# Rows scattered by expert as batches are routed, and LN2 kept in expert order, in a MinGRU and top-1 MoE kernel

## The edit

Routing is done in five units (batches 0-1, 2-3, 4-5, 6, 7). Each expert owns a region in DRAM, and as soon as a unit has its ranks and scores, GpSimd scatters its normalized rows there, 32 scatters in all. A row has 130 columns: 128 of x, the score and the token's number. Three tables list 8, 8 and 23 tiles of 128 rows; SyncE reads expert and row numbers from them and loads the tile and its w1 from DRAM by plain DMAs. TensorE computes the centred sum and the logits in one accumulation of x and h against a 136-column matrix, in place of the addition, the transposes and the logit matmuls. The inverse deviations of both layernorms are computed on VectorE by nine small instructions (an integer first guess and two steps) in place of the power on GpSimd and of ScalarE's square root. Residual and second layernorm are done per pair of tiles in expert order, and GpSimd scatters the finished rows to the output, 36 scatters; rows without a token have a number out of bounds. The main part has 36 tiles in place of 40; up to 3 more are done in a conditional part. VectorE's waits and counts on its own chain of instructions are cut from the diff below, as are most waits, the rest of the table and the conditional part.

```diff
-G = 2
-BG = B // G
-TG = BG * TB
-NG = TG * P
...
+UNITS = [[0, 1], [2, 3], [4, 5], [6], [7]]
+UNIT_OF = [u for u, batches in enumerate(UNITS) for _ in batches]
+TABLE_UNIT = [1, 2, 4]
+DONE = [0, 8, 16]
+MAIN = 36
+REST = (N + E * (P - 1)) // P - MAIN
+LISTED = [8, 8, MAIN + REST - 16]
+PAIRS = MAIN // 2
+QUADS = [(q, q + 2) for q in range(0, PAIRS - 2, 2)] + [(PAIRS - 2, PAIRS - 1), (PAIRS - 1, PAIRS)]
+REG = N + P
+SPARE = E * REG
+SPARE_TILES = MAIN + REST - N // P
+ROWS = SPARE + SPARE_TILES * P
+W = C + 2
+NO_TOKEN = 65535
...
-    x1_dram = [nc.dram_tensor(f"x1_rows_{g}", (NG, C), f32).ap() for g in range(G)]
-    o_dram = [nc.dram_tensor(f"expert_out_rows_{g}", (SG * P, C), f32).ap() for g in range(G)]
+    ENG = mybir.EngineType
+    xs_dram = nc.dram_tensor("rows_by_expert", (ROWS, W), f32).ap()
...
+            def load_pairs(q, n):
+                r = round_of(2 * q)
+                e = experts_of(ENG.SP, 2 * q, 2 * n)
+                for j in range(n):
+                    if q + j >= W1_RING:
+                        sp.wait_ge(up_done, q + j - W1_RING + 1)
+                    for i in range(2):
+                        sp.dma_start(w1x[:, (q + j) % W1_RING, i, :],
+                                     w1_rows[bass.ds(e[2 * j + i] * P, P), :]).then_inc(w1_done[q + j], 16)
+                row = rows_of(ENG.SP, 2 * q, 2 * n)
+                if 2 * q == DONE[r]:
+                    sp.wait_ge(scattered[r], 16 * TB * (B // 2 if r == 0 else 2))
+                    if r == 2:
+                        sp.wait_ge(filled, 16 * E)
+                for j in range(n):
+                    for i in range(2):
+                        sp.dma_start(xg[:, 2 * (q + j) + i, :],
+                                     xs_dram[bass.ds(row[2 * j + i], P), :]).then_inc(xg_done[q + j], 16)
+            sp.wait_ge(blank_stored, 16)
+            for r in range(3):
+                if r == 2:
+                    sp.wait_ge(fill_done, 1)
+                    for e0 in range(0, E, 4):
+                        at = load_values(ENG.SP, fill[0:1, e0:e0 + 4], SPARE - P, "an expert has at most N rows of its REG")
+                        for i in range(4):
+                            sp.dma_start(xs_dram[bass.ds(at[i], P), :], blank[:, :]).then_inc(filled, 16)
+                sp.wait_ge(table_done, r + 1)
+                last = PAIRS if r == 2 else DONE[r + 1] // 2
+                for q in range(DONE[r] // 2, last, 2):
+                    load_pairs(q, 2)
...
+            def x_part(s):
+                if s == 0:
+                    pe.wait_ge(center_ready, 2)
+                    pe.wait_ge(x1_done, s - 1)
+                    nc.tensor.matmul(s_ps[:, TB * (s % 2) + j, 0:C + E], xT[:, s * S + j * P:s * S + (j + 1) * P], center[:, :],
+                                     start=(j % 2 == 0), stop=False, skip_group_check=True)
+            def h_part(s):
+                pe.wait_ge(h_done, s + 1)
+                for j in range(TB):
+                    last = nc.tensor.matmul(s_ps[:, TB * (s % 2) + j, 0:C + E], h[:, s % RING4, j * P:(j + 1) * P], center[:, :],
+                                            start=False, stop=True, skip_group_check=True)
...
+            x_part(0)
+            gates(1)
+            h_part(0)
+            x_part(1)
+            gates(2)
+            h_part(1)
+            gates(3)
+            rank(0)
+            for s in range(2, B):
+                x_part(s)
+                h_part(s)
+                if s + 2 < B:
+                    gates(s + 2)
+                if s in (3, 5):
+                    rank(UNIT_OF[s])
+            rank(3)
+            rank(4)
...
             def normalize(s):
-                if s < BG:
-                    act.wait_ge(rstd_done, s + 1)
-                else:
-                    act.wait_ge(nmr_late, (s - BG) // 2 + 1)
-                for t in range(s * TB, TB // 2 if s == 0 else (s + 1) * TB):
-                    last = nc.scalar.activation(x1[:, t, :], x1[:, t, :], ACT.Identity, bias=nmr[:, t:t + 1], scale=rstd[:, t:t + 1])
+                act.wait_ge(rstd_done, s + 1)
+                for j in range(TB):
+                    t = s * TB + j
+                    last = nc.scalar.activation(rows[:, t, 0:C], s_ps[:, TB * (s % 2) + j, 0:C], ACT.Copy, scale=rstd[:, t:t + 1])
                 last.then_inc(x1_done, 1)
...
+            def scatter_rows(u):
+                r = [u <= t for t in TABLE_UNIT].index(True)
+                pool.wait_ge(slot_done, u + 1)
+                pool.wait_ge(score_done, u + 1)
+                for s in UNITS[u]:
+                    pool.wait_ge(x1_done, s + 1)
+                    for t in range(s * TB, (s + 1) * TB):
+                        nc.gpsimd.indirect_dma_start(out=xs_dram, out_offset=bass.IndirectOffsetOnAxis(ap=slot[:, t:t + 1], axis=0),
+                                                     in_=rows[:, t, :], in_offset=None).then_inc(scattered[r], 16)
+            def scatter_outputs(i, done_sem):
+                nc.gpsimd.indirect_dma_start(out=out_d, out_offset=bass.IndirectOffsetOnAxis(ap=token_of(i), axis=0),
+                                             in_=y[:, i, :], in_offset=None, bounds_check=N - 1, oob_is_err=False).then_inc(done_sem, 16)
+            pool.wait_ge(marks_ready, 1)
+            for u in range(len(UNITS)):
+                scatter_rows(u)
+            for i in range(MAIN):
+                pool.wait_ge(y_done, i + 1)
+                scatter_outputs(i, out_stored)
...
+            def after_tokens(s):
+                u = UNIT_OF[s]
+                nt = TB * len(UNITS[u])
+                whole = UNITS[u][-1] == s
+                ts, us = tiles(s), unit_tiles(u)
+                logits = s_ps[:, TB * (s % 2):TB * (s % 2) + TB, C:C + E]
+                dve.wait_ge(stok_done, s + 1)
                 for j in range(TB):
+                    nc.vector.bn_stats(st1[:, s % 2, j, :], s_ps[:, TB * (s % 2) + j, 0:C])
+                nc.vector.reduce_max(mx[:, ts], logits, AX.X)
                 for j in range(TB):
+                    nc.vector.bn_aggr(mv[:, s % 2, j, :], st1[:, s % 2, j, :])
+                nc.vector.tensor_tensor(gap[:, ts, :], logits, over(mx[:, ts], E), ALU.subtract).then_inc(gap_done, 1)
+                n = TB
+                X, Y0, A, BB, Y1, A2, W2_, T = (rs[:, i, 0:n] for i in range(8))
+                nc.vector.tensor_scalar(X, mv[:, s % 2, :, 1], LN_EPS, -RS_ALPHA, ALU.add, ALU.mult)
+                if whole:
+                    dve.wait_ge(gap_done, s + 1)
+                    nc.vector.scalar_tensor_tensor(out=key[:, 0:nt, :], in0=gap[:, us, :], scalar=0.0,
+                                                   in1=cf[:, CF_DESC:CF_DESC + nt * E].rearrange("p (t e) -> p t e", e=E),
+                                                   op0=ALU.is_equal, op1=ALU.mult)
+                nc.vector.tensor_scalar(Y0.bitcast(i32), X.bitcast(i32), -0.5, RS_GUESS, ALU.mult, ALU.add)
+                if whole:
+                    nc.vector.reduce_max(kmx[:, 0:nt], key[:, 0:nt, :], AX.X)
+                nc.vector.tensor_tensor(A, Y0, Y0, ALU.mult)
+                if whole:
+                    if u == 0:
+                        dve.wait_ge(preset, 4)
+                    nc.vector.tensor_tensor(by_tile(oh[u][:, :, 1:]), key[:, 0:nt, :], over(kmx[:, 0:nt], E), ALU.is_equal)
+                nc.vector.tensor_tensor(BB, A, X, ALU.mult)
+                if whole:
+                    reset = reset8 if nt == 2 * TB else reset4
+                    nc.vector.tensor_tensor_scan(incl[u][:, :, :].rearrange("p e t -> p (e t)"), reset[:, :, :].rearrange("p e t -> p (e t)"),
+                                                 oh[u][:, :, :].rearrange("p e t -> p (e t)"), 0.0, ALU.mult, ALU.add).then_inc(incl_done, 1)
+                nc.vector.scalar_tensor_tensor(out=Y1, in0=BB, scalar=RS_STEP, in1=Y0, op0=ALU.add, op1=ALU.mult)
+                nc.vector.tensor_tensor(A2, Y1, Y1, ALU.mult)
+                nc.vector.tensor_tensor(W2_, A2, X, ALU.mult)
+                nc.vector.scalar_tensor_tensor(out=T, in0=W2_, scalar=RS_P, in1=W2_, op0=ALU.add, op1=ALU.mult)
+                nc.vector.scalar_tensor_tensor(out=rstd[:, ts], in0=T, scalar=RS_Q, in1=Y1, op0=ALU.add, op1=ALU.mult).then_inc(rstd_done, 1)
+            def slots(u):
+                nt = TB * len(UNITS[u])
+                us = unit_tiles(u)
+                dve.wait_ge(rstd_done, UNITS[u][-1] + 1)
+                nc.vector.tensor_tensor(sgap[:, us, :], gap[:, us, :], over(rstd[:, us], E), ALU.mult).then_inc(sgap_done, 1)
+                dve.wait_ge(rank_done, u + 1)
+                nc.vector.tensor_tensor(rsel[:, :, 0:nt], route_ps[:, RANK:RANK + E * nt].rearrange("p (e t) -> p e t", t=nt),
+                                        oh[u][:, :, 1:], ALU.mult)
+                if u + 1 < len(UNITS):
+                    nc.vector.tensor_copy(oh[u + 1][:, :, 0], incl[u][:, :, nt])
```

(222 more changed lines are left out.)

949 lines of the change are left out of this document (334 added, 615 removed).

## The program it belongs to

```python
# x: (8, 512, 128) f32
k = x @ Wz.T + bz;  pre = x @ Wh.T + bh
h[t] = sigmoid(-k[t]) * h[t-1] + sigmoid(k[t]) * g(pre[t])   # h[-1] = 0.5, computed in logs; g(v) = v+0.5 if v>=0 else sigmoid(v)
x = layernorm(x + h)                                          # over the 128 channels
# MoE with 8 experts, top 1, per token
logits = (x @ w_red) @ normalized(wg).T;  gates = softmax(logits)
e = argmax(gates);  score = max(gates)
o = (gelu(x @ W1[e] + b1[e]) @ W2[e] + b2[e]) * score         # 128 -> 256 -> 128
x = layernorm(x + o)
```

## Baseline

| what | us |
|---|---|
| median of 3 timed runs | 141.18 (140.0 to 141.53) |
| span of the profiled execution | 138.1 |
| busy: TensorE matmul / weight load | 83.2 / 67.8 |
| busy: VectorE | 93.4 |
| busy: ScalarE | 79.5 |
| busy: GpSimd | 89.2 |

### Its profile

The page is one execution under the profiler, slowest core; times in us unless marked ns, Lnnn a source line. Parts: engine busy times, 40 slices in busy tenths (PEclk is TensorE's granted clock), DMA queues, the critical chain, the costliest instruction groups (busy, mean ns, idle before and its releaser), DMA issues.

```text
span 138.1 us, 2276 instructions
## 1 busy us (share of the span) xinstructions
PE 83.2 (60%) x530; PEld 67.8 (49%) x530; DVE 93.4 (68%) x369; ACT 79.5 (58%) x209; POOL 89.2 (65%) x100
## 2 busy tenths in 40 slices
PE   0899996197696991959999999999800000000000
PEld 0345656125254891959999999999700000000000
DVE  1269998995999968882667846543269578664562
ACT  4159672973547547575766866776685650550540
POOL 3034359632788798888777777777778777877700
PEclk9999996555868655589999999999995555555555
DMA  4999993063112120728544354554442445244334
GB/s 120 284 314 349 337 297 107 0 204 104 38 38 59 38 57 19 177 48 229 126 113 113 107 147 97 135 99 141 110 136 57 129 120 133 75 112 116 109 81 114
DMA packets 20653, 17.93 MB, mean 130 GB/s; under 512 B 2192, under 2 KB 17568, under 8 KB 20640
## 3 DMA queue, kind: packets, MB, share of 16 engines
q1 hardware_dynamic: 18336, 13.06, 31.7%
q0 software_dynamic: 2304, 4.72, 14.5%
HBM read 10.56 MB, written 7.21 MB: 129 GB/s over the span
## 4 chain that ended last, share of the span: by engine, by line
POOL 37%; DVE 26%; issue 14%; PE 14%; DMA 4%; ACT 1%; POOLq 1%; SPq 0%; DVEq 0%
POOL og L680 21%; POOL xg L666 17%; DVE h L759 6%; DVE zcand L752 3%; PE bank L334 3%; PE bank L403 3%; DVE st L769 3%; DVE cand L746 2%; DVE sT L766 2%; DMA og<-expert_out_rows,slot 2%; DMA xT<-xT_dram 2%; PE bank L324 2%; PE bank L312 1%; PE bank L313 1%; PE bank L421 1%
## 5 line engine op out<-in xcount | busy, mean ns | idle before, releaser
L666 POOL DMA_INDIRECT xg<-x_rows,gidx x40 | 41.6, 1039 | 16.5 <-issue 11.6
L680 POOL DMA_INDIRECT og<-expert_out_rows,slot x32 | 30.3, 946 | 9.8 <-issue 9.8
L564 ACT ACTIVATE hgT<-bank,b 128x128 f32<-128x128 f32 x80 | 22.7, 367 | 11.4 <-PE bank L403 10.8
L421 PE MATMUL bank<-w,hgT 128*128 x160 | 22.2, 284 | 2.2 <-ACT hgT L564 2.2
L403 PE MATMUL bank<-xgT,w1x 128*128 128x128 f32 x160 | 23.2, 292 | 0.0
L421 PEld LDWEIGHTS bank<-w,hgT 128*128 128x128 f32 x160 | 20.3, 199 | 2.6 <-issue 2.6
L403 PEld LDWEIGHTS bank<-xgT,w1x 128*128 128x128 f32 x160 | 21.2, 206 | 0.4 <-ACT xgT L537 0.4
L933 DVE TENSOR_TENSOR osb<-bank,b 128x128 f32<-128x128 f32 x40 | 9.7, 285 | 13.3 <-PE bank L421 13.3
L957 DVE SCALAR_TENSOR_TENSOR og<-og,score,x 128x128 f32<-128x128 f32 x32 | 10.9, 343 | 10.4 <-DMA og<-expert_out_rows,slot 9.3
L530 ACT ACTIVATE og<-og,nmr,rstd 128x128 f32<-128x128 f32 x28 | 11.6, 481 | 7.0 <-DVE nmr L972 7.0
L312 PE MATMUL bank<-xT,gate_w 128*128 128x512 f32 x16 | 12.2, 856 | 4.1 <-DMA xT<-xT_dram 4.1
(11 more groups left out here) (99 smaller groups left out, 134.0 us busy)
## 6 DMA issues: line engine op xcount, KB each, us to landing
expert_out_rows<-osb SPq DMA_DIRECT2D x20, 128.0 KB
xT<-xT_dram SPq DMA_DIRECT2D x8, 256.0 KB, 5.8
x_rows<-x SPq DMA_DIRECT2D x8, 256.0 KB, 2.6
out_dram<-og SPq DMA_DIRECT2D x6, 256.0 KB, 2.3
w<-w_dram SPq DMA_DIRECT2D x1, 1024.0 KB, 10.6
xg<-x_rows,gidx POOLq DMA_INDIRECT x40, 3.1
ch<-ch_dram SPq DMA_DIRECT2D x1, 604.0 KB, 6.7
b<-b_dram SPq DMA_DIRECT2D x1, 512.0 KB, 4.8
```

The source lines that it names most:

```text
L421: last = nc.tensor.matmul(o, hgT[:, q % 2, j, k, :], w2f[:, bass.ds(e[j] * H + k * C, C)], start=(k == 0), stop=(k == H // P - 1))
L564: last = nc.scalar.activation(hgT[:, q % 2, j, k, :], hT_ps[q % 2][:, (j * (H // P) + k) * P:(j * (H // P) + k + 1) * P], ACT.Gelu, bias=b ...
L666: nc.gpsimd.indirect_dma_start(out=xg[:, first_tile(q) + j, :], out_offset=None, in_=x1_dram[g], in_offset=bass.IndirectOffsetOnAxis(ap=gi ...
L680: nc.gpsimd.indirect_dma_start(out=og[:, i, :], out_offset=None, in_=o_dram[g], in_offset=bass.IndirectOffsetOnAxis(ap=slot[:, g, t:t + 1] ...
```

## Measured

The kernel now needs 6.5% more time.

The changed kernel takes 149.9 us (149.69 to 150.36), the kernel before 141.13 us on the same chip: a ratio of 1.0649, with an interval of 1.0583 to 1.0714. It is slower by 8.8 us; the forecast was 3.9 us slower, 145 us. The profiled execution took 149.69 us and has a span of 147.8 us. Some executions are in a slower state; a ratio is taken over the fast runs alone and a median over all, so that the two medians don't divide exactly to the ratio.

A forecast was written before the change was run, and what follows sets the result against it. The prediction took VectorE's instruction stream to bound both stages: gate stage about 80 us, 18 pairs 56 us and end 5.5 us give a 141.5 us span, plus 3 us to time, about 145 us, range 132 to 157.

The forecast's parts named there:

- the term for the end of the kernel: After the last pair: two normalizations, two scatters and a landing, 5.5 us.
- the term for the gate stage: First stage, set by VectorE: 8 + 69 us plus a few stalls, about 80 us; TensorE may reach a similar length.
- GpSimd's indirect DMAs set the kernel before: Kernel before: 40 token gathers and 32 of expert outputs at about 1.25 us, 90 us; the change leaves 85 us.
- about 195 small instructions: VectorE, gate stage: inverse deviations, routing units and tables add these at 0.19 us each, 37 us.
- 18 pairs at 3.1 us on VectorE: Expert stage: 2.15 us of tile work and 1 us of small-instruction chains a pair, 56 us in all.
- a pair at GpSimd's pace: Expert stage: GpSimd's two output scatters take 2.5 us a pair of tiles, under VectorE's 3.1 us.
- the 141.5 us predicted: Whole kernel: span as the sum of gate stage, 18 pairs and end.
- 3 had been assumed: Whole kernel: 3 us between span and time, as before, added to the 141.5 us span.
- The way to a faster kernel that was named: Short VectorE instructions overlap; expert tiles from 70 us, 2.5 us a pair: 124, about 130 with waits; faster by over 1% 0.31.

## Looking back

### Why the prediction was right in direction and too small in size

The forecast was 145 us, 132 to 157, slower with a chance of 0.59; measured 149.9 us against 141.13 before. The main cause of the slower time is VectorE's stream of instructions, which became the longest of all: 108.6 us busy in 547 instructions, before 93.4 us in 369. Cutting 126 small instructions out of it, seven from each of the eight inverse deviations of LN1 and of the ten of LN2, gave 139.3 us, a ratio of 0.996 (0.992 to 1.001) to the kernel before: the whole loss was gone. A second part of the loss stands behind VectorE's last instruction: from the landing of the last output at 143.0 us to 147.5 us all engines wait for a closing instruction of GpSimd, which was hidden in the kernel before. Without it the changed kernel would end some 4.5 us sooner (an estimate from these two times, not tried).

The mechanism was forecast. The step that failed is the term for the end of the kernel, 5.5 us, which was 9.5 us, together with the wait before the first expert tile, which began 2.5 us after the end of the term for the gate stage.

- GpSimd's indirect DMAs set the kernel before, 72 in 90 us, and would no longer set this one. Right for the changed kernel: GpSimd's busy time fell by 18 us, its share of the chain that ended last from 37% to 3%, and replacing the 36 output scatters by plain DMAs at about half their cost to GpSimd took only 2.7 us off. For the kernel before it is read from that 37%; no run changed that kernel.
- The gate stage would take VectorE about 80 us. Nearly right: it was done at 78.6 us. Cutting the LN1 chain alone saved 6.5 us, so VectorE and not TensorE set it. The working has a slip: about 195 small instructions were put in, but the parts named, 8 x 9, 5 x 13 and 3 x 14, make 179, 3 us less at 0.19 us each. That the term came so close is in part luck.
- Left out: the handover. At 78.6 us VectorE had nothing to do for 3.9 us. TensorE had begun the matmuls with w1 for the first tiles only at 76.5 us, and was busy throughout the 3.9 us with these tiles (granted clock 0.55 there, so mostly at 1.2 GHz); VectorE's first add began at 82.5. That is 2.5 us over the term of 80.
- 18 pairs at 3.1 us on VectorE, 56 us in all. Right: 55.8 us. The small instructions came 0.197 us apart, where 0.19 was taken from a row of 161 ns and a wait. Cutting the LN2 chain alone saved 4.4 us, where a pair at GpSimd's pace would have saved 9: the 36 scatters, which take GpSimd at least 46 us, then filled all but 3 us of the stretch from their first to their last, and TensorE waited up to 3.9 us for a tile. Which of the two took the missing half was not separated.
- The end, 5.5 us from VectorE's last instruction: two normalizations, two scatters and a landing. This is the mis-sized term: it was 9.5 us. Normalizing and the two scatters took 3.6 us, and then 5.9 us passed to the end of the span. The landing isn't what lasted: SyncE's wait for it ended 1.1 us after the last scatter's instruction, at 143.0 us. GpSimd's closing DRAIN, which the forecast has no term for, lasted until 147.5 us, 5.6 us after its last DMA instruction, and the other engines' last events came behind it. With plain DMAs from GpSimd it ended 5.7 us after the last one, so the scatter's form isn't the reason. In the kernel before it ended 6.0 us after GpSimd's last gather and was hidden, as SyncE's last store landed 0.9 us later; that is why nothing of it could be seen in the time there. What GpSimd does in its DRAIN stays open, and no run of the changed kernel had its last output stored by another engine. The Trainium skill, page "DMA: Bandwidth & Descriptors", section "Anatomy of one DMA — SWDGE (gpsimd) path", puts about 2 us of fixed cost on one DMA, most of it the receipt of the write. The trace agrees for the last scatter: 2.1 us from its start to the end of SyncE's wait for it.

The sum in spans: 2.5 us more for the handover and 4.0 us more for the end, less 0.2 us for the pairs, are the 6.3 us between the 141.5 us predicted and 147.8. Between span and time there were 1.9 us, where 3 had been assumed, which hid part of it by luck.

The way to a faster kernel that was named, an expert stage from 70 us on at 2.5 us a pair and 124 to 130 us, did not come even with both chains cut: VectorE's first add on a tile was at 72.9 us, but TensorE waited 6.3 us for a tile, behind SyncE's row of DMAs, and the kernel took 139.3 us.

### What to carry to other kernels

When an engine is taken off the critical path, add up the instruction stream of the one that inherits the work, in instructions and not in elements: an instruction on four columns costs VectorE 0.197 us in a dependent chain, and 126 of them were worth 10.6 us here. That is less than half of 126 x 0.197 = 25 us, since part of them overlapped with other VectorE work and other waits came up behind them. Consider an inverse square root for many tiles at once, or on an engine that has time, before it is put on the busiest one for every four tiles; neither was tried here. And count as terms of their own the handover between stages and what closes the program after the last DMA. A closing wait that is hidden before a change, as GpSimd's DRAIN was, can come out after it: look in the trace for sequencer instructions too, which the busy times leave out.

### What the runs showed of the hardware that had not been expected

- GpSimd's DRAIN at the end of the program ended 5.6 to 6.0 us after its last DMA instruction: 141.9 to 147.5 in the changed kernel, 139.4 to 145.1 with plain DMAs, 137.0 to 142.7 with the LN2 chain cut, and 130.9 to 136.9 in the kernel before, where its last DMA was a gather. Its length varies (5.6 to 11.7 us in these four), as it can begin before the last DMA instructions have run.
- SyncE issues DMAs whose addresses come from registers 0.52 us apart; two pairs of tiles with their w1 take it 5 us. Leaving 20 of these DMAs out saved 0.4 us, and 1.35 us with the LN2 chain cut.
- An indirect scatter costs GpSimd the same as a gather, 0.98 against 0.95 us and 0.30 us to the next; a plain DMA of the same 64 KB costs it 0.54 us.
